# A second product by one level of Strassen's algorithm, over pairs of row tiles, in two sweeps over W's columns

## The diff under test

W is cut in two halves along both its sides, a pair of row tiles in two halves along its columns and in its two tiles. Seven products of pieces (sums and differences of those quarters) take the place of eight, and four sequences of them are gathered in PSUM, with a reading to SBUF after each product. The first sweep runs the 476 first columns of each half of W, with the 36 columns of gate and lora_A beside four of the pieces; the second runs the other 548 in two parts of 274. y's seven pieces of a pair are made, split, transposed by DMA and written to DRAM (`a_pieces`) in the first sweep, and fetched again in the second. W's pieces for the second sweep are made during the first and parked in DRAM (`b_pieces`) until the arena is free. All 16 result tiles of stage 1 go to DRAM, and their columns are loaded again in each sweep. y is scaled by one power of two for each of W's eight row groups of 128 (the last four share one), in place of one for each row of W.

```diff
+    HC = D // 2
+    C0 = 476
+    C1 = HC - C0
+    CN = C1 // 2
+    NX = C0 + EXT
+    KP = KT // 2
+    PIECES = 7
+    PAIRS = TILES // 2
+    WITH_EXT = (0, 1, 3, 6)
+    EARLY = 4
+    h_t = nc.dram_tensor("h_scratch", (TILES, P, D), F32).ap()
+    a_d = nc.dram_tensor("a_pieces", (PAIRS * PIECES, P, D), F16).ap()
+    b_d = nc.dram_tensor("b_pieces", (PIECES, P, KP, 2 * C1), F16).ap()
...
+        def units(p, j):
+            w = PIECES * (p - 1) + j
+            return [PIECES * (w // 6) + i for i in ((0, 1), (2,), (3,), (4, 5), (6,), ())[w % 6]] if w < 6 * KP else []
+        QUAD = ((0, 0), (1, 1), (0, 1), (0, 0), (1, 1), (0, 1), (1, 0))
...
         # sync: DMA issue
+            def piece_transpose(q):
+                sp.wait_ge(s_pl, q + 1)
...
+                sp.dma_start_transpose(home[place_a(q)], HL[:, q % 2, :]).then_inc(s_at[q % 2], 16)
...
+            for p in range(1, PAIRS):
+                for j in range(PIECES):
+                    if j == 0 and p + 2 < PAIRS:
+                        h_rows(p + 2)
+                    q = PIECES * (p + 1) + j - 2
+                    if q < PIECES * PAIRS:
+                        piece_transpose(q)
+                    if ends(p, j) is not None:
+                        rest_raw(ends(p, j) + 1)
+                    if p == PAIRS - 1:
+                        if j >= 1:
+                            rest_fetch(j - 1)
+                        if j == 6:
+                            rest_columns(0)
+                            rest_columns(1)
+                        if j >= 2:
+                            piece_fetch(PIECES * PAIRS + j - 2)
+                if p + 1 < PAIRS:
+                    first_columns(p + 1)
...
         # gpsimd: DMA issue
+            def piece_park(q):
+                pool.wait_ge(s_at[q % 2], 16 * (q // 2 + 1))
+                nc.gpsimd.dma_start(a_d[q], home[place_a(q)].rearrange("p k m -> p (k m)")).then_inc(
+                    s_as[place_a(q)], 16)
+            def rest_park(u):
+                pool.wait_ge(s_bl, u + 1)
+                nc.gpsimd.dma_start(b_d[u % PIECES][:, u // PIECES, :],
+                                    BO[:, u % 2].rearrange("p h c -> p (h c)")).then_inc(s_bo[u % 2], 16)
...
+            for p in range(1, PAIRS):
+                for j in range(PIECES):
+                    q = PIECES * (p + 1) + j - 2
+                    if q < PIECES * PAIRS:
+                        piece_park(q)
+                    if j == 3:
+                        z_park(p - 1)
+                    for u in units(p, j):
+                        rest_park(u)
+                    if j == 5:
+                        first_out(p - 1)
...
         # scalar
+            def piece_high(q):
+                p, j = q // PIECES, q % PIECES
...
+                    act.wait_ge(s_at[q % 2], 16 * (q // 2))
...
+                A(HL[:, q % 2, 0:HC], piece_source(q), ACT.Identity).then_inc(s_ph, 1)
...
+            for p in range(1, PAIRS):
+                for j in range(PIECES):
+                    if p + 1 < PAIRS:
+                        piece_high(PIECES * (p + 1) + j)
+                    for u in units(p, j):
+                        rest_high(u)
+                    if j == 2:
+                        z_out(p - 1)
+                    if p + 2 < PAIRS:
+                        if j == 1:
+                            pair_sums(p + 2)
+                        elif j in (3, 4):
+                            pair_squares(p + 2, j - 3)
+                        elif j == 5:
+                            pair_sqrt(p + 2)
+                        elif j == 6:
+                            pair_norm(p + 2)
...
         # vector
+            def piece_low(q):
+                dve.wait_ge(s_ph, q + 1)
+                v.tensor_tensor(HL[:, q % 2, HC:D], piece_source(q), HL[:, q % 2, 0:HC], ALU.subtract).then_inc(s_pl, 1)
...
+                if j == 0:
+                    dve.wait_ge(s_norm, 10 * (p + 1))
+                    v.tensor_tensor(T1a, T1a, T2a, ALU.subtract).then_inc(s_ps, 1)
+                    dve.wait_ge(s_ps, 4 * p + 1)
+                    v.tensor_tensor(T2a, T2a, T2b, ALU.add).then_inc(s_ps, 1)
+                elif j == 1:
+                    dve.wait_ge(s_ps, 4 * p + 2)
+                    v.tensor_tensor(T2a, T2b, T1a, ALU.subtract).then_inc(s_ps, 1)
+                elif j == 3:
+                    dve.wait_ge(s_ps, 4 * p + 3)
+                    v.tensor_tensor(T1b, T1b, T2a, ALU.subtract).then_inc(s_ps, 1)
...
+            w_step1(5)
+            w_step2(5)
+            w_step3(5)
+            pair_scale(1)
+            for kp in (6, 7):
+                w_step1(kp)
+                w_step2(kp)
+                w_step3(kp)
+            piece_low(7)
+            product_out(0, 0)
...
+            for p in range(1, PAIRS):
+                for j in range(PIECES):
+                    if j >= 1:
+                        product_out(p, j - 1)
+                    elif p >= 2:
+                        product_out(p - 1, 6)
+                    if j == 0 and p >= 2:
+                        route(p - 1)
+                    if j == 5 and p + 2 < PAIRS:
+                        pair_var(p + 2)
+                    if p + 1 < PAIRS:
+                        piece_low(PIECES * (p + 1) + j)
+                    for u in units(p, j):
+                        rest_low(u)
+                    if j in (3, 4):
+                        first_delta(p - 1, 2 * j - 6)
+                        first_delta(p - 1, 2 * j - 5)
+                    if p + 2 < PAIRS:
+                        if j == 2:
+                            pair_mean(p + 2)
+                        elif j == 5:
+                            pair_scale(p + 2)
...
         # tensor
-            def products(s, c, kts, first):
-                a, b = CUT[c], CUT[c + 1]
-                for kt in kts:
+            def product(b, a_piece, i, kps, first, c0, c1):
+                for kp in kps:
                     for yh, wh in ((0, 0), (0, 1), (1, 0)):
-                        mm = mmul(bank[c][:, 0:b - a], YT[:, s % 2, yh, kt, :], W(kt, wh, a, b),
...
+                        mm = mmul(bank[b][:, 0:c1 - c0], a_piece[:, yh * KP + kp, :], W(kp, i, wh, c0, c1),
...
+            def pair(p):
+                for j in range(PIECES):
+                    q = PIECES * p + j
+                    if j == 0:
+                        if p == 1:
+                            pe.wait_ge(s_epi, place[(TILES - 1, NCH - 1)] + 1)
+                        else:
+                            pe.wait_ge(s_rd, rd(p - 2, 6))
+                    elif j == 1:
+                        pe.wait_ge(s_rd, rd(0, 0) if p == 1 else rd(p - 1, 3))
+                    elif j == 3:
+                        pe.wait_ge(s_rd, rd(0, 1) if p == 1 else rd(p - 1, 5))
+                    else:
+                        pe.wait_ge(s_rd, rd(p, {2: 0, 4: 2, 5: 1, 6: 4}[j]))
+                    if j in WITH_EXT:
+                        pe.wait_ge(s_ex, 4 * p + {0: 0, 1: 0, 3: 2, 6: 3}[j])
+                    piece_here(q)
+                    product(bank1(p, j), home[place_a(q)], j, range(KP), j in (0, 1, 3), 0,
+                            NX if j in WITH_EXT else C0).then_inc(s_pr, 1)
...
+            first_pair()
+            for p in range(1, PAIRS):
+                pair(p)
+            for p in range(PAIRS):
+                rest_pair(p)
```

More of the change, by code:

```diff
@@ L111, in early, with W, W2, place_a @@
             return arena[:, a:a + 2 * D].bitcast(F32)
-        def W(kt, half, a=0, b=WC):
-            return arena[:, (2 * kt + half) * WC + a:(2 * kt + half) * WC + b]
+        def W(kp, piece, half, a, b):
+            o = kp * REGION + (2 * piece + half) * PW
+            return arena[:, o + a:o + b]
+        def W2(kp, first, second, half):
+            pieces = arena[:, kp * REGION:(kp + 1) * REGION].rearrange("p (i h c) -> p i h c", i=PIECES, h=2)
+            return pieces[:, first:second + 1:second - first, half, 0:NX]
+        tail = KP * REGION
+        home = [YT[:, i, :, :] for i in range(4)] + [
+            arena[:, tail + i * D:tail + (i + 1) * D].rearrange("p (k m) -> p k m", k=KT) for i in range(2)] + [
+            S1h[:, D:2 * D].rearrange("p (k m) -> p k m", k=KT)]
+        def place_a(q):
+            if q < PIECES:
+                return (0, 1, 6, 2, 3, 4, 5)[q]
+            return (q - PIECES) % 6
+        def before_a(q):
+            return max((v for v in range(q) if place_a(v) == place_a(q)), default=None)
+        def turn_a(q):
+            return sum(1 for v in range(q + 1) if place_a(v) == place_a(q))
+        def X0(p):
+            buf = X[:, 0, :] if p % 2 == 0 else T[:, :]
+            return buf[:, 0:4 * C0].rearrange("p (t h c) -> p t h c", t=2, h=2)
+        flat = X[:, :, :].rearrange("p a d -> p (a d)")
+        def X1(p):
+            return flat[:, (p % 4) * W1C:(p % 4 + 1) * W1C].rearrange("p (t h c) -> p t h c", t=2, h=2)
+        def TS(p, t):
```

(183 more changed lines are left out.)

972 lines of the change are left out of this document (585 added, 387 removed).

## What the kernel has to compute

```python
def fake_quant(x, scale, zp):
    q = jnp.clip(jnp.round(x / scale + zp), 0, 255)
    return (q - zp) * scale

# first product: layernorm(x) @ ctx, both quantized, per batch
x = x + tanh(g_xattn) * matmul(fake_quant(layernorm(x)), fake_quant(ctx))

# second product: 2048 x 2048 weights, 4 experts with LoRA of rank 8
y = layernorm(x)
top1 = argmax(y @ gate_w.T + expert_bias)
base = y @ W_up.T
delta = one_hot(top1) * ((y @ lora_A.T) @ lora_B.T)
x = x + tanh(g_ffn) * (base + delta)
```

## Baseline

| what | before |
|---|---|
| time, median of 3 runs (lowest to highest) | 955.2 us (954.27 to 955.97) |
| span of the profiled execution | 954.3 us |
| TensorE busy | 933.0 us, 98% |
| VectorE busy | 472.7 us, 50% |
| ScalarE busy | 231.1 us, 24% |
| second product's matmuls (L1099) | 683.0 us, 71% of the chain that ended last |
| mean granted TensorE clock | 0.998 |
| HBM read, written | 90.38 MB, 29.37 MB |

### One profiled run, no edit

One profiled execution on the slowest core, in us unless ns is written; L12 is line 12 of the kernel. 1 busy time (PEld: TensorE's weight loads), 2 busy tenths in 40 slices (PEclk: granted clock), 3 DMA queues, 4 the chain that ended last, 5 costly groups with the idle time before them and its releaser, 6 DMA issues.

```text
span 954.3 us, 12290 instructions
## 1 busy us (share of the span) xinstructions
PE 933.0 (98%) x5182; PEld 496.2 (52%) x5182; DVE 472.7 (50%) x1022; ACT 231.1 (24%) x192; POOL 16.6 (2%) x40
## 2 busy tenths in 40 slices
PE   3999999999999999999999999999999999999998
PEld 1444444444455555555555555555555555555554
DVE  6684666787786725344351625343342615343322
ACT  5975777675650100000000000000000000000000
POOL 0001000010000000000000000000000000000000
PEclk9999999999999999999999999999999999999999
DMA  8999987679974422222223222222223222121211
GB/s 344 421 392 397 384 316 288 242 260 311 291 199 133 133 89 45 89 45 89 54 80 94 75 98 45 89 45 89 45 89 89 67 66 45 45 45 45 45 45 45
DMA packets 89497, 138.40 MB, mean 145 GB/s; under 512 B 74352, under 2 KB 74496, under 8 KB 75136
## 3 DMA queue, kind: packets, MB, share of 16 engines
q1 hardware_dynamic: 83504, 95.88, 32.1%
q0 software_dynamic: 3488, 24.92, 6.7%
q10 hardware_dynamic: 2448, 16.78, 4.3%
HBM read 90.38 MB, written 29.37 MB: 125 GB/s over the span
## 4 chain that ended last, share of the span: by engine, by line
PE 96%; ACT 2%; DVE 1%; DMA 1%; issue 0%; SPq 0%; ACTq 0%
PE bank L1099 71%; PE bank L1038 22%; PE bank L1108 1%; PE bank L1015 1%; ACT arena L446 1%; DMA rows<-in_x 1%; DVE bn L635 0%; ACT rows_T L434 0%; ACT halves L416 0%; DVE arena L706 0%; SPq L291 0%; PE bank L1114 0%; DVE ln L639 0%; ACT ln L410 0%; DVE rows L815 0%
## 5 line engine op out<-in xcount | busy, mean ns | idle before, releaser
L1099 PE MATMUL bank<-arena,rows_T 128*128 128x416 f16 (+1 forms) x3840 | 683.0, 339 | 0.0
L1099 PEld LDWEIGHTS bank<-arena,rows_T 128*128 128x128 f16 x3840 | 372.6, 97 | 304.5
L1038 PE MATMUL bank<-arena,rows_T 128*128 128x512 bf16 x1024 | 224.8, 381 | 2.0 <-DVE arena L706 2.0
L1038 PEld LDWEIGHTS bank<-arena,rows_T 128*128 128x128 bf16 x1024 | 99.7, 98 | 121.0 <-issue 4.3
L815 DVE SCALAR_TENSOR_TENSOR rows<-bank,derived,rows 128x416 f32<-128x416 f32 (+2 forms) x80 | 49.7, 639 | 210.5 <-PE bank L1099 210.5
L482 ACT ACTIVATE z_stack_T<-bank 96x128 f16<-96x128 f16 x16 | 4.4, 273 | 553.7 <-PE bank L1114 553.7
L635 DVE BATCH_NORM_STATS2 bn<-rows 128x6 f32<-128x512 f32 x124 | 76.7, 678 | 6.3 <-DMA rows<-in_x 6.3
L755 DVE SCALAR_TENSOR_TENSOR route<-bank,derived,scal 128x4 f32<-128x4 f32 x16 | 3.5, 221 | 109.1 <-PE bank L1099 109.0
L696 DVE SCALAR_TENSOR_TENSOR rows<-bank,derived,rows 128x512 f32<-128x512 f32 x60 | 44.7, 747 | 24.8 <-PE bank L1038 24.5
L823 DVE SCALAR_TENSOR_TENSOR rows<-bank,z_back_scale,rows 128x512 f32<-128x512 f32 x64 | 45.1, 746 | 10.0 <-PE bank L1108 6.0
L734 DVE SCALAR_TENSOR_TENSOR halves<-normed,ln,halves 128x2048 f16<-128x2048 f32 x14 | 32.9, 2351 | 29.0 <-ACT halves L476 29.0
(11 more groups left out here) (104 smaller groups left out, 283.4 us busy)
## 6 DMA issues: line engine op xcount, KB each, us to landing
arena<-in_ctx SPq DMA_DIRECT2D x22, 1024.0 KB, 15.1
stage<-in_w SPq DMA_DIRECT2D x17, 1042.0 KB, 5.8
out<-rows ACTq DMA_DIRECT2D x15, 1024.0 KB, 3.9
h_scratch<-rows POOLq DMA_DIRECT2D x11, 1024.0 KB, 9.1
rows<-h_scratch SPq DMA_DIRECT2D x11, 1024.0 KB, 4.8
stage<-in_ctx SPq DMA_DIRECT2D x10, 1024.0 KB, 9.3
rows<-in_x POOLq DMA_DIRECT2D x10, 1024.0 KB, 9.1
normed<-in_w SPq DMA_DIRECT2D x7, 1042.0 KB, 5.9
```

Of the source, the lines that this page charges most:

```text
L1038: mm = mmul(bk, q1T[:, t % 4, kt, :], Q(b, n, kt), start=(kt == 0), stop=(kt == KT - 1 and not slow), skip_group_check=True)
L1099: mm = mmul(bank[c][:, 0:b - a], YT[:, s % 2, yh, kt, :], W(kt, wh, a, b), start=(first and kt == kts[0] and yh == 0 and wh == 0), stop=(k ...
```

## A guess before measuring

The prediction took TensorE to bound the kernel, with VectorE and the queues limiting six first-sweep pairs after the change. It summed 955.2 - 84 (fewer columns) + 44 (those pairs) + 10 (W's last pieces) = 925 us, range 896 to 968.

## On the chip

New time over old: 1.2137, so slower.

The changed kernel takes 1159.05 us (median of 4 runs, 1154.25 to 1161.27) against 954.74 us (median of 4 runs, 953.62 to 955.97) for the kernel before: 1.2137 times as long, 95% interval 1.2106 to 1.2168. The forecast was 925 us.

The account below looks back on a forecast made before the run.

Parts of the forecast that it names:

- The gain of 84 us by fewer columns: Second product's matmuls: 1.60 million streamed columns fall to 1.40 million at 0.427 ns each, 683.0 us to 599, 84 us less.
- The second sweep is TensorE's: In the second sweep TensorE's matmuls set the time, 39 us a pair, with nearly all the added work in the first.
- About 43 us for each of the six pairs that prepare others, 44 us given back: First sweep: VectorE's 38 to 42 us and the queues exceed TensorE's 35.6 a pair, so about 43 each, 44 given back.
- The queues' load as the other bound, up to 48 us a pair: First sweep, each pair: transposes 17 us plus parked pieces, rows and output 30 us, up to 48 where they don't overlap.
- About 10 us more at the handover: After the first product, where W's last pieces are made: about 10 us more.
- The strongest way to the other side, 980 us at 52 us a pair: Transposes queue behind parked pieces; two half buffers pass a piece every 7 us; 98 us go back; slower had chance 0.18.

## Review

### Why the prediction was wrong

The main cause of the 204 us: in the first sweep a pair of row tiles takes as long as a chain of waits, through small buffers and in engines and queues that take everything in order, and not as long as its busiest engine. There are two such lines. y's pieces pass two half buffers (`halves`) and a DMA transpose; W's pieces for the second sweep pass one buffer of raw rows and two of halves (`stage`), which are free again when the park in DRAM has landed. Pairs 2 to 7 took 371.4 us for matmuls that need 218. With the making of W's pieces for the second sweep left out they took 332.5 us, and with y's pieces also made two products later in the order, at the same work and bytes, 273.7 us. For the whole kernel both together took 106 us off (1053.3 in place of 1159.05 us); W's pieces left out alone took 39 us off, and the later order alone added 17.

The order of the waits is shown by these runs. That the buffers' depth makes them so long is read from the trace, where ScalarE waits 135 us in pairs 2 to 7 for a transpose to free a half buffer; no run made a buffer deeper. And pairs 2 to 7 are 153 of the 287 us lost against what the matmuls need; 115 lie ahead of them, at the handover from the first product and in pairs 0 and 1, and 19 in the second sweep.

Point by point:

- **The gain of 84 us by fewer columns: right.** 599 us were forecast for the matmuls at 0.427 ns a column. From 858.2 to 1155.7 us the second sweep runs 2545 matmuls, nearly all of 274 columns, in 297.5 us without a gap: 116.9 ns each, 0.427 ns a column. Smaller matmuls cost nothing extra. The Trainium skill's page "TensorE: Matmul & The Clock Gate", in the section "Wait — 56ns, not 53.3ns?", gives columns over 2.4 GHz plus about 2.5 ns for matmuls back to back at the full clock. For 274 columns an estimate from it is 116.7 ns, and the trace agrees with 116.9.
- **"The second sweep is TensorE's": right but for its start.** TensorE is busy in 27 of its first 40 us; it ends 19 us later than its matmuls need.
- **About 43 us for each of the six pairs that prepare others, 44 us given back: wrong, and the step that failed.** It took the work of the busiest engine and of the queues as a pair's time, and in the sum put the waits between them at nothing. The work was about right: VectorE's was put at 38 to 42 us a pair (its own terms add up to 36), and VectorE is busy 37.4 us at the mean of pairs 1 to 6, which are the six. But they take 66.9 us at the mean (82.5 for pair 1, 54.8 to 69.6 for the others), 401 us together in place of 258. Pairs 2 to 7, which the runs compare, take 61.9 us each. The loop is this. A transpose needs a free place, which is the end of a product (the issuing queue waits 105 us for that in pairs 2 to 7); it lands 5.4 us after its issue at the median, 13.3 at the worst; only then can ScalarE write the next high half into the one of two buffers that came free; VectorE stands idle for it (11.6 us at the start of pair 3), and behind it in VectorE's order waits the evacuation that TensorE needs for the product after next. The Trainium skill's page "TensorE: Matmul & The Clock Gate", in the section "Architectural detail: the array is 16× 32×32, not 1× 128×128", calls the queues of ScalarE and VectorE strict first in, first out, and that is how the trace reads: the evacuation at 538.94 us followed the piece it did not need.
- **The queues' load as the other bound, up to 48 us a pair: not too high, and not what binds here.** The DMA engines' mean busy share of 0.86 over pairs 2 to 7 is 53 us a pair. With 5.4 of 11.6 MB a pair taken away the share fell to 0.69 and the six pairs got 33 us shorter, 5.5 each: load lengthens the waits and doesn't set them. It may be the next bound. With y's pieces made later the share was 0.95 where W's pieces were left out, and 1.05 (a sum over queues that overlap) with all the work and W's transfers put ahead of y's; no run took load away there.
- **About 10 us more at the handover: wrong in size, and only a part of it named.** The second product begins 22 us later: the first product's last matmul ends 12 us later, and TensorE then waits 10.0 us for the transposes of y's first pieces. Pairs 0 and 1 lose 93 us. The making of W's last pieces, which the 10 us were for, is worth 17 us of that: with it cut to 8 columns the kernel took 1142.4 us. In the trace the rest is y's pieces of pairs 0 and 1, made one after the other with no product to hide behind; no run took these apart, so that part is read and not shown.
- **The strongest way to the other side, 980 us at 52 us a pair: the right mechanism, half of its size.** It named the two half buffers and put a piece at 7 us. A piece takes 8.8 (371.4 us over 42), 7.9 with W's pieces for the second sweep left out, and 8.1 with the parked bytes cut. The sum also left out the clock. Pairs 2 to 7 had a mean granted clock of 0.84: after the wait of 9.46 us in pair 3 the granted clock was 0.50 from 539.7 to 543.7 us, the lower of TensorE's two levels (1.2 and 2.4 GHz), and the 24 matmuls from 539.7 us on took 7.91 us in place of 4.9. Where the waits got shorter this came back in part: the clock was 0.93 with W's pieces left out and y's made later.

With W's pieces left out and y's made later the kernel still took 1053.3 us, 98 more than before: the handover stayed (148 us for pairs 0 and 1), and so did 41 us of idle in pairs 2 to 7, 35 of them waits for VectorE's evacuations. With all the work, the best order tried (y's pieces later, W's transfers ahead of y's) took 1119.6 us, 39 less than the change.

### What to carry to other kernels

A sum of each engine's work is a lower bound: here a pair took 62 us where 43 were added up. As this case reads, the time comes near the bound only where every buffer is deep enough for the latency of the loop that frees it. Before moving work to engines that look idle, follow one piece through its whole loop (place free, transfer, landing, writer, reader, and what stands behind them in each in-order queue), and divide by the number of buffers: here a piece took 8.8 us with two buffers, so its loop is about 18 us, 5 to 13 of them the transpose's landing, and TensorE needed 5.2 us a piece. If one such chain, or line, is freed and nothing happens, look for a second line before giving up the theory: here one remedy alone gained 39 us, the other alone lost 17, and both together gained 106.

### What the runs showed of the hardware

- A DMA transpose of half the size did not land in half the time: 5.4 us at the median (4.2 at the least, 13.3 at the most, beside other transfers) against 6.7 us for the whole one before.
- TensorE's lower clock made the waits dearer: in pairs 2 to 7 it was busy 254.9 us for matmuls that need 218 at the full clock.
- Matmuls of 274 columns, each with its own weight load, ran without a gap at 116.9 ns, the same 0.427 ns a column as those of 416.
